# Gated cross-attention and routed experts on one core: a reordered opening, and masks that arrive as bfloat16

### Which function is being tuned?

```python
def attn(v, k, q, mask, W_merge, b_merge):
    scores = jnp.einsum('bqd,bkd->bqk', q, k) / jnp.sqrt(128)
    scores = jnp.where(mask, -1e9, scores)
    atted = jnp.einsum('bqk,bkd->bqd', softmax(scores), v)
    return jnp.einsum('bdl,ol->bdo', jnp.swapaxes(atted, -1, -2), W_merge) + b_merge

def ffn(x, Wr, W1, b1, W2, b2):              # 4096 tokens, 8 experts, 128 -> 512 -> 128
    probs = softmax(x @ Wr)
    e = argmax(probs)                        # each token goes to one expert
    return max(probs) * (gelu(x @ W1[e] + b1[e]) @ W2[e] + b2[e])

x = x + tanh(g_xattn) * attn(ctx, ctx, layernorm(x), mask, W_merge, b_merge)
x = x + tanh(g_ffn)   * ffn(layernorm(x))
```

### What was edited?

GpSimd issues four transfers of the mask that write bfloat16 from bytes, and its conversion of the mask by arithmetic goes; the diagonal that multiplies the mask on TensorE holds the factor -2^100 in place of 1. The transfers of `x` are cut in five, the gates come on ScalarE's queue, and the context's order is moved. For the first group the reciprocal root is made by ScalarE (Ln and Exp); in groups 0 and 1 half of the normalization is VectorE's. The first two groups have their own order on each engine, and in the later ones the scores of the next group stand ahead of the transposes of `x1`.

```diff
+XLOADS = [(0, 1), (1, 2), (2, 4), (4, 6), (6, 8)]
+QSETS = [(0, 1), (1, 2), (2, 3), (3, 4), (4, 6), (6, 8)]
 # SyncE
-            load_in("x", 0)
-            sp.dma_start(gates_b_sb[:, :], gates_b.partition_broadcast(P)).then_inc(gates_in, 16)
-            load_in("x", 1)
-            load_in("mask", 0)
+            load_x(0)
+            load_x(1)
             load_in("ct", 0)
             sp.dma_start(wm_wr_sb[:, :], wm_wr).then_inc(small_in, 16)
...
 # GpSimd
+            def load_mask(i):
+                gs = slice(*LOADS[i])
+                nc.gpsimd.dma_start(mb[:, gs, :], mask.rearrange("p (g b) k -> p g (b k)", b=G)[:, gs, :]
+                                    ).then_inc(mk_in[i], 16)
+            load_mask(0)
...
-            for m in (ident, ident_b):
-                nc.gpsimd.affine_select(out=m[:, :], in_=m[:, :], compare_op=ALU.not_equal, fill=1.0,
+            for m, fill in ((ident, 1.0), (mask_w, MASKED)):
+                nc.gpsimd.affine_select(out=m[:, :], in_=m[:, :], compare_op=ALU.not_equal, fill=fill,
...
-            def mask_bias(g):
-                pool.wait_ge(mk_in[load_of(g)], 16)
-                nc.gpsimd.tensor_scalar(mb[:, g, :], mk[:, G * g:G * g + G, :].rearrange("p b k -> p (b k)"),
-                                        MASKED / 2, 2.0, ALU.mult, ALU.mult).then_inc(mask_up, 1)
...
-            for g in range(NG - 1):
-                rstd_q(g)
-                if g == 1:
-                    merge_bias()
-                if g == 2:
-                    first_indirect()
-                mask_bias(g)
+            load_mask(1)
+            rstd_q(1)
+            merge_bias()
+            load_mask(2)
+            rstd_q(2)
+            load_mask(3)
+            rstd_q(3)
+            first_indirect()
+            rstd_q(4)
 # ScalarE
+            nc.scalar.dma_start(gates_b_sb[:, :], gates_b.partition_broadcast(P)).then_inc(gates_in, 16)
+            nc.scalar.preload_act_table_set("natural_log_exp_and_others")
+            sc.wait_ge(ident_up, 1)
+            rstd_first()
+            norm_q(0, range(0, G // 2))
+            q_copy(0)
             nc.scalar.preload_act_table_set("exp_and_others")
             sc.wait_ge(gates_in, 16)
             nc.scalar.activation(tg[:, :], gates, ACT.Tanh).then_inc(gates_up, 1)
+            softmax_exp(0)
+            norm_q(1, range(0, G // 2))
+            q_copy(1)
+            mix_copy(0)
             nc.scalar.preload_act_table_set("natural_log_exp_and_others")
-            sc.wait_ge(consts, 1)
-            norm_q(0)
-            q_copy(0)
+            softmax_exp(1)
+            x1_copy(0)
+            norm_q(2)
+            q_copy(2)
...
 # VectorE
-            stats_q(0)
-            aggregate_q(0)
-            stats_q(1)
-            aggregate_q(1)
+            stats_of(0)
             shift_q(0)
+            norm_half(0)
+            stats_of(1)
+            row_max(0)
+            shift_q(1)
+            norm_half(1)
...
 # TensorE
-                nc.tensor.matmul(s_ps[g % 2][:, :], ident_b[:, :], mb[:, g, :], start=True, stop=False,
+                nc.tensor.matmul(s_ps[g % 2][:, :], mask_w[:, :], mb[:, g, :], start=True, stop=False,
...
+            scores(0)
+            pe.wait_ge(small_in, 16)
+            nc.tensor.matmul(l_ps[:, 0:E], mean_w[:, :], wr, start=True, stop=True).then_inc(wr_mean, 1)
+            busy(h_ps, 6)
+            turn_q(1)
+            masks(1)
+            busy(h_ps, 1)
+            mix(0)
+            scores(1)
+            merge(0)
+            busy(h_ps, 2)
+            masks(2)
+            turn_x1(0)
+            mix(1)
+            turn_q(2)
+            scores(2)
...
                 if i + 1 < NG:
                     masks(i + 1)
-                if 1 <= i < NG + 1:
+                if i + 1 < NG:
+                    scores(i + 1)
+                if i < NG + 1:
                     turn_x1(i - 1)
```

More of the change, by code:

```diff
@@ L80, in build @@
         ct = sb("ct", [P, B, S])
-        mk = sb("mk", [P, B, S], U8)
         w1 = sb("w1", [P, E, F + FC])
@@ L91, in build @@
         ident = sb("ident", [P, P])
-        ident_b = sb("ident_b", [P, P], BF16)
+        mask_w = sb("mask_w", [P, P], BF16)
         ones_b = sb("ones_b", [P, P], BF16)
@@ L98, in build @@
         first_w = sb("first_w", [P, G, E])
-        half = sb("half", [P, G])
+        half = sb("half", [P, 2 * G])
+        epsd = sb("epsd", [P, 1])
         t_f = sb("t_f", [P, RB * STEP])
@@ L205, in build @@
         dn_ps = [bank[7], bank[5], bank[6]]
-        x_in = [sem(f"x_in{i}") for i in range(len(LOADS))]
+        x_in = [sem(f"x_in{i}") for i in range(len(XLOADS))]
         ct_in = [sem(f"ct_in{i}") for i in range(len(LOADS))]
@@ L218, in build @@
         pool_const = sem("pool_const")
+        ident_up = sem("ident_up")
         consts = sem("consts")
@@ L227, in build @@
         var1 = sem("var1")
+        log1 = sem("log1")
+        rstd0 = sem("rstd0")
         rstd1 = sem("rstd1")
         shift1 = sem("shift1")
+        normed0 = sem("normed0")
         normed1 = sem("normed1")
-        mask_up = sem("mask_up")
         q_turned = sem("q_turned")
@@ L285, in load_of, with xload_of, qset_of @@
             return next(i for i, (a, b) in enumerate(LOADS) if a <= g < b)
+        def xload_of(g):
+            return next(i for i, (a, c) in enumerate(XLOADS) if a <= g < c)
+        def qset_of(g):
+            return next(i for i, (a, c) in enumerate(QSETS) if a <= g < c)
         def row_of(s):
@@ L297, in load_in, with load_x @@
                 bs = slice(LOADS[i][0] * G, LOADS[i][1] * G)
-                dst, src, done = {"x": (xs, x, x_in), "mask": (mk, mask, mk_in), "ct": (ct, ctx_t, ct_in),
-                                  "cn": (cn, ctx_n, cn_in)}[what]
+                dst, src, done = {"ct": (ct, ctx_t, ct_in), "cn": (cn, ctx_n, cn_in)}[what]
                 sp.dma_start(dst[:, bs, :], src[:, bs, :]).then_inc(done[i], 16)
-            load_in("x", 0)
-            sp.dma_start(gates_b_sb[:, :], gates_b.partition_broadcast(P)).then_inc(gates_in, 16)
-            load_in("x", 1)
-            load_in("mask", 0)
+            def load_x(i):
+                bs = slice(XLOADS[i][0] * G, XLOADS[i][1] * G)
+                sp.dma_start(xs[:, bs, :], x[:, bs, :]).then_inc(x_in[i], 16)
+            load_x(0)
+            load_x(1)
             load_in("ct", 0)
             sp.dma_start(wm_wr_sb[:, :], wm_wr).then_inc(small_in, 16)
-            for what, i in [("x", 2), ("mask", 1), ("ct", 1), ("cn", 0), ("x", 3), ("cn", 1), ("mask", 2), ("ct", 2),
-                            ("mask", 3), ("cn", 2), ("ct", 3), ("cn", 3)]:
+            load_x(2)
+            load_in("cn", 0)
+            load_in("ct", 1)
+            load_x(3)
+            for what, i in [("cn", 1), ("ct", 2), ("cn", 2)]:
+                load_in(what, i)
+            load_x(4)
+            for what, i in [("ct", 3), ("cn", 3)]:
                 load_in(what, i)
@@ L343, in _ @@
         def _(pool):
+            def load_mask(i):
[3 more added lines that the diff above has]
+            load_mask(0)
+            nc.gpsimd.memset(ident[:, :], 0.0)
+            nc.gpsimd.memset(mask_w[:, :], 0.0)
+            nc.gpsimd.memset(eps[:, :], EPS)
+            nc.gpsimd.memset(epsd[:, :], EPS * D)
+            nc.gpsimd.memset(ones_b[:, :], 1.0)
             nc.gpsimd.memset(zrow[:, :], 0.0)
-            nc.gpsimd.memset(ident[:, :], 0.0)
-            nc.gpsimd.memset(ident_b[:, :], 0.0)
-            nc.gpsimd.memset(ones_b[:, :], 1.0)
             nc.gpsimd.memset(before[:, :], 1.0)
@@ L351, in _ @@
             nc.gpsimd.memset(zero8[:, :], 0.0)
-            nc.gpsimd.memset(eps[:, :], EPS)
             nc.gpsimd.memset(mean_w[:, :], 1.0 / D)
@@ L362, in _ @@
             nc.gpsimd.affine_select(out=upto[:, :], in_=upto[:, :], compare_op=ALU.is_ge, fill=0.0,
-                                    base=0, pattern=[[-1, P]], channel_multiplier=1)
+                                    base=0, pattern=[[-1, P]], channel_multiplier=1).then_inc(ident_up, 1)
             def count_up(to, pattern, base, channel_multiplier):
@@ L376, in _, with rstd_q @@
             count_up(first_w[:, :, :], [[0, G], [-1, E]], E, 0).then_inc(consts, 1)
-            def mask_bias(g):
-                pool.wait_ge(mk_in[load_of(g)], 16)
-                nc.gpsimd.tensor_scalar(mb[:, g, :], mk[:, G * g:G * g + G, :].rearrange("p b k -> p (b k)"),
-                                        MASKED / 2, 2.0, ALU.mult, ALU.mult).then_inc(mask_up, 1)
-            def rstd_q(g):
-                bs = slice(G * g, G * g + G)
-                pool.wait_ge(aggr1, g + 1)
+            def rstd_q(k):
+                first, end = QSETS[k]
+                bs = slice(G * first, G * end)
+                pool.wait_ge(aggr1, end)
                 nc.gpsimd.tensor_scalar(ve1[:, bs], ag1[:, bs, 1], EPS, float(D), ALU.add, ALU.mult).then_inc(var1, 1)
-                pool.wait_ge(var1, g + 1)
```

(160 more changed lines are left out.)

### What does the profiler show before the change?

The page is one execution under the profiler, slowest core; times in us unless marked ns, Lnnn a source line. Parts: engine busy times, 40 slices in busy tenths (PEclk is TensorE's granted clock), DMA queues, the critical chain, the costliest instruction groups (busy, mean ns, idle before and its releaser), DMA issues. The chain is left out here.

```text
span 151.7 us, 4096 instructions
## 1 busy us (share of the span) xinstructions
PE 129.6 (85%) x1077; PEld 119.8 (79%) x1077; DVE 117.7 (78%) x542; ACT 112.3 (74%) x382; POOL 94.3 (62%) x129
## 2 busy tenths in 40 slices
PE   0887839989999989515999999999999999999990
PEld 0254539888889877414999999999999999999980
DVE  0757397899889899969998978878888888888620
ACT  3586576898999674334778888888888888888750
POOL 7788674347877777778732865555555555555563
PEclk9999986999999999975599999999999999999999
DMA  3899999995111111116431322222222222210100
GB/s 116 253 347 406 427 435 433 439 342 110 41 55 41 51 59 54 56 57 142 111 75 58 86 77 73 71 73 74 59 69 67 66 72 64 71 36 18 35 27 5
DMA packets 12006, 19.54 MB, mean 129 GB/s; under 512 B 2225, under 2 KB 8884, under 8 KB 11344
## 3 DMA queue, kind: packets, MB, share of 16 engines
q1 hardware_dynamic: 9680, 14.92, 29.8%
q0 software_dynamic: 2304, 4.37, 8.7%
HBM read 14.36 MB, written 5.37 MB: 130 GB/s over the span
## 5 line engine op out<-in xcount | busy, mean ns | idle before, releaser
L447 POOL DMA_INDIRECT out<-ob,oidx x39 | 39.3, 1007 | 34.1 <-DVE ob L855 32.9
L568 ACT ACTIVATE act<-bank,w1s 128x128 f32<-128x128 f32 x156 | 44.6, 369 | 10.9 <-PE bank L1115 10.9
L1115 PE MATMUL bank<-htt,w1s 128*128 128x128 f32 x312 | 43.0, 283 | 0.0
L1128 PE MATMUL bank<-w2s,act 128*128 128x128 f32 x312 | 42.2, 279 | 0.3 <-ACT act L568 0.3
L411 POOL DMA_INDIRECT table<-rows,slot x32 | 32.7, 1021 | 13.4 <-issue 12.8
L1115 PEld LDWEIGHTS bank<-htt,w1s 128*128 128x128 f32 x312 | 39.6, 199 | 0.0
L1128 PEld LDWEIGHTS bank<-w2s,act 128*128 128x128 f32 x312 | 38.8, 196 | 0.5 <-ACT act L568 0.5
L837 DVE COPY w1s<-w 128x516 f32 x39 | 18.2, 467 | 10.2 <-ACT act L568 8.3
L552 ACT ACTIVATE hln<-hx 128x128 f32<-128x128 f32 x39 | 19.7, 506 | 1.4 <-DMA hx<-table 1.4
L841 DVE COPY w2s<-w 128x512 f32 x39 | 18.9, 485 | 0.0
L855 DVE SCALAR_TENSOR_TENSOR ob<-bank,gp,xz 128x128 f32<-128x128 f32 x39 | 13.3, 340 | 4.2 <-PE bank L1128 4.2
(11 more groups left out here) (136 smaller groups left out, 207.3 us busy)
## 6 DMA issues: line engine op xcount, KB each, us to landing
hx<-table SPq DMA_DIRECT2D x39, 67.0 KB, 2.2
w<-in_w SPq DMA_DIRECT2D x1, 2064.0 KB, 18.3
w<-in_w SPq DMA_DIRECT2D x1, 2048.0 KB, 22.1
xs<-in_x SPq DMA_DIRECT2D x1, 1024.0 KB, 9.0
ct<-in_ctx_t SPq DMA_DIRECT2D x1, 1024.0 KB, 12.1
cn<-in_ctx_n SPq DMA_DIRECT2D x1, 1024.0 KB, 14.0
out<-ob,oidx POOLq DMA_INDIRECT x39, 2.3
table<-zrow SPq DMA_DIRECT2D x1, 536.0 KB, 26.1
```

What stands on the lines that cost most here:

```text
L447: nc.gpsimd.indirect_dma_start(out=out, out_offset=bass.IndirectOffsetOnAxis(ap=oidx[u][:, 0:1].bitcast(U32), axis=0), in_=ob[u][:, :], in ...
L568: last = nc.scalar.activation(act[u][:, cs], up_ps[u][:, cs], ACT.Gelu, bias=w1s[u][:, F + c:F + c + 1])
L1115: last = nc.tensor.matmul(up_ps[u][:, cs], w1s[u][:, cs], htt[u][:, :], start=True, stop=True)
L1128: last = nc.tensor.matmul(dn_ps[u][:, 0:D], act[u][:, cs], w2s[s % STEP][:, cs], start=(c == 0), stop=(c == FC - 1))
```

### How fast was the old version?

| | before |
|---|---|
| median of three executions | 152.69 us |
| the profiled execution | 153.42 us, its span 151.7 us |
| busy: PE, DVE, ACT, POOL | 129.6, 117.7, 112.3, 94.3 us |
| bytes moved by DMA | 19.54 MB, mean 129 GB/s |
| DMA busy share, 5 to 35 us | 0.91 to 1.04 |
| granted TensorE clock, 20 to 25 us | 0.67 |
| granted TensorE clock, 65 to 75 us | 0.61, then 0.50 |

### What happened to the run time?

New time over old: 1.134, so slower.

The changed kernel takes 174.13 us (171.53 to 174.35, four executions) against 152.80 us: ratio 1.134, 95% interval 1.119 to 1.149. It is slower by some 21 us. The profiled execution took 171.53 us, its span is 169.8 us. Ratios are taken over the fast executions of a kernel alone, times are the medians of all, so that a step read from one and from the other can differ by up to 2 us, and the traces of the kernel before (153.42 us) and of Experiment 5 (156.36 us) are of slower executions. The kernel before, run again beside the experiments, took 152.9 us (beside Experiments 1 to 4) and 153.34 us (beside 5 and 6).

A forecast was written before the change was run, and what follows sets the result against it. The prediction took a chain through the first part, about 5.7 us a group up to VectorE's table at 65.1 us, as the bound. A net gain of 3.2 gave 152.7 - 3.2 = 149.5 us, range 146.5 to 153.2.

The forecast's parts named there:

- the strongest case against it: Mask transfers: converting ones slow, first mask past 10 us or third past 23, everything behind waits; 154.5 us, no separate chance.
- Whatever the first part gains or loses until the table of the first tiles moves the end by as much: Whole kernel: VectorE's table closes the first part at 65.1 us; the 39 tiles that follow have untouched code.
- The opening: First three groups: row maxima earlier by 1.6 us (group 0), some 2.5 (group 1) and 3 (group 2).
- the 3 us forecast there: Opening, group 2: its row maximum comes near 21 us instead of 24.06, 3 us earlier.
- The third mask: Opening: issued near 13 us behind the bias, lands at 19 after 6.1 us, wanted near 16; 3 us off at best.
- a warmer clock: Stretch from 20 to 25 us: a faster clock, set against the mask's wait, with no size of its own.
- its gain of 3.2 us: Whole kernel: expected net gain after the third mask's wait and a warmer clock are set against one another.
- In the later groups ... I count nothing.: Later groups: scores fill TensorE's 0.4 us wait, but transposes of x1 slip as much and ScalarE waits; nothing counted.
- GpSimd's conversions are off the chain: First part, GpSimd: mask conversions of 0.62 us each are off the chain, so worth little by themselves.

The follow-up runs named there:

- Experiment 5: Changed kernel with third mask transfer early, roots by single groups, shift of group i+2 right behind row maximum of group i: 154.53 us, ratio 1.016.
- Experiments 1 to 4: Changed kernel with: early third mask, 167.35 us; single roots and shift at pass end, 172.03; both, 164.91; TensorE's order of before in later groups, 173.50.
- 5 and 6: Changed kernel with early mask, single roots, shift right behind row maximum i: 154.53 us; kernel before with only its shift made late: 163.34 us.

### Why was the prediction wrong?

It said 149.5 us, and 154.5 for the strongest case against it (a mask that lands late); the time was 174.13.

**The main cause.** Half of the 21 us is the place of one small VectorE instruction, the shift of the next group's layernorm. The kernel before had it ready 2.5 to 4.5 us before ScalarE took it up in the later groups; the changed kernel makes it behind or just ahead of a row maximum, when ScalarE already stands waiting for it. Put early again, it took 10.4 us off (164.91 to 154.53 us, the third mask early in both and the roots by single groups); put late in the kernel before, with nothing else changed, it took that one from 153.34 to 163.34 us. In the changed kernel the roots of groups 4 and 5, and 6 and 7, made as pairs, came too late as well: the first pair's at 37.03 us for a shift at 37.19, and for the second VectorE waited 2.86 us. With these roots an early place alone would have left VectorE waiting for them; that is read from the rows and was not run. Single roots and early place together took 12.8 us off (167.35 to 154.53 us). The wait is on ScalarE, but it goes round: the copy of x1 comes late, TensorE waits for that, VectorE for TensorE's logits, and so VectorE reaches the next shift late again.

**The second cause.** The third mask transfer was issued at 14.23 us and its mask was there at 22.1. Issued at 6 us it no longer held TensorE, and the time fell from 174.1 to 167.35 us. Making the roots by single groups, and the shift 0.8 us earlier, brought 2.4 us more. In steps from the changed kernel, by the medians: 6.8 (mask), 2.4 (roots), 10.4 (place of the shift), and 1.2 left over (154.53 against 153.34); by the ratios to the kernel before, at 153 us: 4.9, 2.9, 10.3 and 2.4. The steps are in the order in which they were tried, and in another order they could divide otherwise. What the rest is made of was not isolated.

Point by point:

- *Whatever the first part gains or loses until the table of the first tiles moves the end by as much.* Right: the table moved from 64.92 to 84.00 us, 19.1, and the span grew by 18.1.
- *The opening: the row maxima of groups 0, 1 and 2 near 9.5, 15.2 and 21 us.* They came at 10.30, 16.14 and 28.09. The first two were 0.8 and 0.9 us late on the forecast, the direction right. For group 2 even the third mask issued early gave only 23.89, no better than 24.06 before: the 3 us forecast there did not exist.
- *The third mask: issued near 13 us, landing near 19.* The mechanism was right and the size too small. It was issued at 14.23 and took 7.8 us, where 6.1 was taken from an indirect transfer of another shape. And it was set off against a gain and a warmer clock instead of being priced by what stands in line behind it: 4.45 us of TensorE idling became 5 to 7 us of kernel time. The forecast gives no terms for its gain of 3.2 us. By its own numbers 3 us gained for group 2, less a mask that lands at 19 and is wanted at 16, leave nothing, so the gain hung on the clock, and in the 20 to 25 us stretch that was 0.66, as it had been (0.67). The strongest case against it wanted a mask later than 23 us and gave it 154.5 us; the mask came at 22.1, and what stood in line behind it waited all the same.
- *"In the later groups ... I count nothing."* This is the step that failed: the later groups cost some 13 us (single roots and an early shift took off 12.8) where nothing was counted. It looked at the one reordering of the later groups on TensorE, which shows no cost while the other losses stand (put back alone: 173.50 us), and not at VectorE's block. There the kernel before made the shift of group `i + 3` at the end of pass `i`, and the same diff made that of group `i + 1` behind the row maximum of pass `i`. Nor did it look at the roots and shifts made by pairs. In the view of the waits before, ScalarE's wait for the shift was 2.2 us, all of it in the opening, which says only that it was early enough in the later groups, not how near the edge it stood.
- *GpSimd's conversions are off the chain.* Nothing speaks against it: its busy time fell by 4.6 us and bought nothing visible. No run had the converting transfers alone on the kernel before, so their own price stays open; the first mask came in time, before TensorE wanted it at 7.3 us.

**The clock.** Behind the long waits TensorE ran for a time at the lower of its two levels, and that added to the loss; how much of it is the clock's was not isolated. Busy time of each engine (PE, PEld, DVE, ACT, POOL, each with its number of instructions), then granted clock, DMA share and GB/s, in stretches of 5 us, after:

```profile
35.00:40.00 5.00, 2.66 (x19) 2.47 (x17) 2.28 (x14) 2.58 (x8) 3.97 (x4) 0.84 0.17 43
40.00:45.00 5.00, 5.00 (x30) 4.70 (x30) 2.24 (x11) 3.18 (x13) 1.94 (x2) 0.50 0.12 41
```

and before:

```profile
35.00:40.00 5.00, 4.84 (x49) 4.49 (x47) 4.20 (x23) 4.63 (x17) 4.17 (x6) 1.00 0.24 55
40.00:45.00 5.00, 4.79 (x46) 4.74 (x47) 4.34 (x25) 4.54 (x17) 3.89 (x4) 1.00 0.14 46
```

TensorE was busy 2.66 us of five, and in the next five a clock of 0.50 (1.2 of 2.4 GHz) made it busy throughout with 30 instructions instead of 46: a busy engine that gets less done. The clock is a follower here: with the shift early the granted clock was 0.99 or more in every stretch up to 65 us but one. The Trainium skill ("TensorE: Matmul & The Clock Gate", Part 1: The HAM clock gate) says that idling puts the array back to half rate and activity releases it. The trace agrees: the stretch at 0.50 stands behind one in which TensorE was busy for 2.66 us of five.

**The transfer.** The DMA view after (tile, queue, count, KB, us to landing):

```profile
xs<-in_x SPq DMA_DIRECT2D x2, 256.0 KB, 3.5
...
cn<-in_ctx_n SPq DMA_DIRECT2D x2, 256.0 KB, 7.6
...
mb<-in_mask POOLq DMA_DIRECT2D x1, 256.0 KB, 7.8
```

The third mask took 7.8 us to land, and the busy share of the DMA engines was 1.05 or more in each stretch from 10 to 25 us. Transfers of the same 256 KB that convert nothing took 3.5 to 7.6 us in this trace; whether the conversion to bfloat16 adds anything was not isolated. The Trainium skill ("DMA: Bandwidth & Descriptors", Anatomy of one DMA) gives a fit of 2.0 us and bytes over 436 GB/s for a transfer by GpSimd, which would make 2.6 us, an estimate. The trace has three times that, and the measurement decides: for this stretch the landing times of transfers under way at the same time are the better guide.

### What carries over to other kernels?

In a pipeline of several engines in fixed orders, write beside every small producer the time at which its consumer reaches it, from the timeline, and keep that distance when the order is changed: an index such as `g + 2` says nothing of it, and an instruction of 0.15 us in each pass was worth 10 us here. Look one step further back too: an early place is of use only if the instruction's own input, here GpSimd's root, is there by then. When a diff reorders several engines' lists, go through each list for what moved nearer to its consumer, not only through the one where a wait was seen. Issue loads ahead of arithmetic that itself waits on another engine; one line moved up was worth 5 to 7 us.

### What did the runs show of the hardware that was not expected?

TensorE's clock did not fall once but went down and up with the pipeline's stalls through the whole first part of the changed kernel: the granted clock was 0.66, 0.67, 0.50, 0.72 and 0.50 in the stretches that begin at 20, 30, 40, 50 and 60 us, with 1.00, 0.84, 0.97 and 0.84 between them. Not every stall of ScalarE brings it down: with the late shift alone in the kernel before, where ScalarE's waits for it in the later groups were 2.9 to 4.1 us, the stretches up to 65 us stood at 1.00 but for 0.81 and 0.85 from 30 to 40 us and 0.66 from 50 to 55.

And a shift can be made too early as well: in the kernel before, VectorE waited 2.37 us for GpSimd's root of group 3 ahead of the row maximum of group 1, at 17.75 us. With the late shift that wait was gone and groups 1 and 2 came at 14.97 and 20.65 us, 2.8 and 3.4 us earlier, though the kernel as a whole lost 10 us. That the two could be joined was not tried.
